# Softmax sums of eight head pairs inverted together, and transposing loads in place of TensorE transposes, in a two-layer kernel

**Profiler page.** How to read it: one execution, slowest core, us unless ns; L and a number is a source line. 1 busy time by engine, 2 the same in 40 slices (tenths; PEclk the granted TensorE clock), 3 DMA queues, 4 the chain that set the end, 5 groups by cost and what they waited for, 6 DMA issues and landing times.

```text
span 2326.9 us, 33750 instructions; the slowest of 8 cores (2301.8 to 2326.9 us)
## 1 busy us (share of the span) xinstructions
PE 1643.0 (71%) x10259; PEld 780.2 (34%) x10259; DVE 1759.5 (76%) x1578; ACT 1225.2 (53%) x1770; POOL 1167.4 (50%) x561
## 2 busy tenths in 40 slices
PE   1215767667676635877867777777739999967999
PEld 0103434333333323333422222222214444453444
DVE  6868999999999966999789887877756777760111
ACT  1526676665545523555468889899943444430000
POOL 5067788888888841444534444444423555540000
PEclk9756777878879876888957778888869999988999
DMA  5415100141010047885533333333346222115342
GB/s 147 135 47 91 37 19 28 28 91 37 19 37 19 19 118 155 175 171 147 114 81 77 87 83 95 82 86 83 91 107 193 73 73 72 52 53 151 131 144 89
DMA packets 217185, 205.84 MB, mean 88 GB/s; under 512 B 113457, under 2 KB 177522, under 8 KB 216882
## 3 DMA queue, kind: packets, MB, share of 16 engines
q1 hardware_dynamic: 195234, 193.81, 30.3%
q0 software_dynamic: 20912, 8.72, 3.3%
q10 hardware_dynamic: 864, 1.15, 0.1%
HBM read 145.71 MB, written 58.26 MB: 88 GB/s over the span
## 4 chain that ended last, share of the span: by engine, by line
PE 37%; DVE 21%; ACT 12%; issue 11%; DVEq 6%; DMA 6%; POOL 3%; POOLq 2%; SPq 1%; ACTq 1%
PE ps L1380 12%; DVE h_s L698 11%; PE ps L1477 6%; ACT prob L1276 5%; PE ps L1228 4%; PE ps L1206 3%; PE ps L1481 2%; POOL hc_s L712 2%; DMA swp<-raw 2%; ACT dA_s L628 2%; PE ps L797 2%; POOLq L209 2%; PE ps L536 1%; DVEq L1299 1%; DVEq L739 1%
## 5 line engine op out<-in xcount | busy, mean ns | idle before, releaser
L712 POOL TENSOR_TENSOR hc_s<-h_s,C_b 128x1024 bf16<-128x1024 f32 x256 | 549.7, 2147 | 115.5 <-DVE h_s L698 89.6
L1276 ACT ACTIVATE prob<-ps,shf_s 128x512 bf16<-128x512 f32 (+3 forms) x640 | 357.8, 647 | 75.0 <-PE ps L1206 35.3
L628 ACT ACTIVATE dA_s<-delta_b,w_acol 128x1024 bf16<-128x1024 bf16 x256 | 291.3, 1141 | 136.1 <-DVE h_s L698 135.1
L751 POOL TENSOR_TENSOR q_v<-q_v,q_rs 128x1024 f32<-128x1024 f32 (+1 forms) x84 | 193.4, 2302 | 312.9 <-DVE q_rs L743 312.8
L787 POOL TENSOR_TENSOR q_w<-q_r,q_ns 128x1024 bf16<-128x1024 bf16 (+1 forms) x132 | 246.9, 1871 | 199.5 <-DVE q_r L770 199.5
L536 PE MATMUL ps<-diag,uT_s 128*128 128x128 bf16 x2048 | 189.2, 247 | 208.2 <-DVE h_s L698 206.0
L698 DVE TENSOR_TENSOR_SCAN h_s<-dA_s,carry,ps 128x1024 f32<-128x1024 bf16 x128 | 289.6, 2322 | 8.3 <-PE ps L536 7.9
L698 DVE TENSOR_TENSOR_SCAN h_s<-dA_s,ps 128x1024 f32<-128x1024 bf16 x128 | 282.8, 2264 | 16.0 <-PE ps L536 14.4
L536 PEld LDWEIGHTS ps<-diag,uT_s 128*128 128x128 bf16 x2048 | 148.8, 111 | 334.7 <-issue 331.7
L1228 PE MATMUL ps<-prob,v_s 128*64 128x512 bf16 (+3 forms) x640 | 145.0, 448 | 81.7 <-ACT av_s L1262 81.5
L1380 PE MATMUL ps<-wg_b,xqT 128*128 128x512 bf16 (+1 forms) x768 | 169.8, 364 | 27.8 <-DMA xqT<-xq_scr 22.4
(11 more groups left out here) (138 smaller groups left out, 2800.8 us busy)
## 6 DMA issues: line engine op xcount, KB each, us to landing
q_v<-w_gate SPq DMA_DIRECT2D x22, 512.0 KB, 4.1
q_v<-w_up SPq DMA_DIRECT2D x22, 512.0 KB, 4.1
hq_t<-hq_scr SPq DMA_DIRECT2D x16, 704.0 KB, 4.3
hq_scr<-hT SPq DMA_DIRECT2D x80, 128.0 KB, 1.8
xa<-x SPq DMA_DIRECT2D x16, 512.0 KB, 8.6
C_b<-c_scr SPq DMA_DIRECT2D x32, 256.0 KB, 6.8
xp_s<-x SPq DMA_DIRECT2D x16, 512.0 KB, 4.3
x_scr<-xp_s SPq DMA_DIRECT2D x16, 512.0 KB, 3.2
```

The costliest lines, as they stand in the source:

```text
L628: act.activation(slot(t["dA_s"], s % 3, HF), slot(t["delta_b"], u % 2, HF), Act.Exp, scale=t["w_acol"][:, dc * 16 + n:dc * 16 + n + 1]).th ...
L712: pool.tensor_tensor(slot(P.t["hc_s"], s % 5, HF), slot(P.t["h_s"], s % 3, HF), slot(P.t["C_b"], n, HF), Alu.mult).then_inc(P.sem("sc_hc"), 1)
L751: pool.tensor_tensor(blocks(slot(P.t["q_v"], k % 3, 1024)[:, 0:w], w), blocks(src, w), rs, Alu.mult).then_inc(P.sem("q_v"), 1)
L1276: act.activation(slot(P.t["prob"], (2 * V + hh) % 8, 512)[:, lo:512], P.bank(2 * (V % 2) + hh)[:, lo:512], Act.Exp, bias=P.t["shf_s"][:, c ...
```

**Timings so far.**

| what | value |
| --- | --- |
| time, median of 3 | 2324.21 us (2322.75 to 2324.22) |
| profiled execution, its own time | 2328.65 us |
| its span, slowest core | 2326.9 us (cores 2301.8 to 2326.9) |
| attention, about | 1148 to 1729 us, 581 us |
| gate and up, about | 1729 to 2067 us |
| TensorE busy | 1643.0 us (71%) |
| VectorE busy | 1759.5 us (76%) |
| ScalarE busy | 1225.2 us (53%) |
| GpSimd busy | 1167.4 us (50%) |
| DMA packets | 217185, of them 113457 under 512 B |

**Computes.**

```python
def fp4_linear(x, w):
    xq = fp4_quant_dequant(x)      # blocks of 16 along the last dim: scale by max/6, round to a grid of 8
    wq = fp4_quant_dequant(w)
    return jnp.einsum('bsk,nk->bsn', xq, wq)
...
attn = softmax(causal(q @ k.T / 8))                    # 16 heads of 64
out = (attn @ v).reshape(b, n, 1024) @ w_o
h = silu(fp4_linear(x, w_gate)) * fp4_linear(x, w_up)  # 2816 wide
x = x + out + fp4_linear(h, w_down)
```

**Patch.** The product with ones is replaced by one with a comb: a 128x64 slice of a matrix that is one in a single column, so that head pair dc's sums land in row dc of each half of bank 6, and a chunk's eight pairs gather in one bank. VectorE inverts that bank once a chunk. TensorE then spreads each pair's row of inverses over 64 rows by an f32 product with a picking matrix, and VectorE multiplies the copied values by it, eight groups later than before. The values of odd and even groups go to two banks. Quantised tiles are stored as they are, in rows, and every load of them (x, the three weights, h) becomes a transposing DMA; `q_turn`, its copies and their buffers go. The rounded tile `q_r` is f32 in place of bf16, and the gate and up stage has three sets of banks in place of two.

```diff
@@ quantised tiles
-def q_turn(P, pe, k, w, bank):
-    pe.wait_ge(P.sem("q_done"), k + 1)
-    ...
-    for i in range(w // 128):
-        mm = pe.transpose(bank.bitcast(BF16)[:, i * 128:(i + 1) * 128], ...)
-    mm.then_inc(P.sem("q_turned"), 1)
...
 def call_store(P, sp, k):
-    sp.wait_ge(P.sem("q_evicted"), k + 1)
-    sp.dma_start(out=scr[o // 128:(o + w) // 128].rearrange("k p m -> p k m")[:, :, i * 128:(i + 1) * 128],
-                 in_=slot(P.t["wT"], k % 2, 1024)[:, 0:w]...)
+    sp.wait_ge(P.sem("q_done"), k + 1)
+    sp.dma_start(out=P.d["xq_scr" if src == "xn" else WSCR[src]][i * 128:(i + 1) * 128, o:o + w],
+                 in_=slot(P.t["q_w"], k % 3, 1024)[:, 0:w]).then_inc(P.sem(f"q_out{k % 3}"), 16)
...
 def step_scalar(P, act, p):
-        act.copy(slot(P.t["wT"], k % 2, 1024)[:, 0:w],
-                 call_bank(P, k).bitcast(BF16)[:, 0:w]).then_inc(P.sem("q_evicted"), 1)
@@ attention
 def att_av(P, pe, g, V, kt):
-    if kt == 0 and g >= 1:
-        pe.wait_ge(P.sem("at_taken"), g)
+    if kt == 0 and g >= 2:
+        pe.wait_ge(P.sem("at_taken"), g - 1)
+    if kt == 0 and dc == 0:
+        pe.wait_ge(P.sem("at_inverted" if c else "at_consts"), max(c, 1))
-            w = t["v_s"][:, at:at + 64] if b == 0 else t["c_ones128"][:, 0:64]
-            mm = pe.matmul(P.bank(4 + b)[64 * hh:64 * hh + 64, lo:512], w, prob, ...)
+        pe.matmul(P.bank(4 + g % 2)[64 * hh:64 * hh + 64, lo:512], t["v_s"][:, at:at + 64], ...)
+    for hh in range(2):
+        mm = pe.matmul(P.bank(6)[64 * hh:64 * hh + 64, lo:512], t["c_comb"][:, 7 - dc:71 - dc],
+                       slot(t["prob"], (2 * V + hh) % 8, 512)[:, lo:512],
+                       start=(dc == 0 and kt == 0), stop=(dc == 7 and kt == 4 * c + 3))
+def att_spread(P, pe, g):
+    pe.wait_ge(P.sem("at_inverted"), g // 8 + 1)
+    if g >= 1:
+        pe.wait_ge(P.sem("at_norm"), g if g <= 24 else max(24, g - 3))
+    for hh in range(2):
+        r = slice(64 * hh, 64 * hh + 8)
+        mm = pe.matmul(spread_bank(P, g)[64 * hh:64 * hh + 64, :], P.t["c_pick"][r, dc * 64:dc * 64 + 64], P.t["rcp_s"][r, :],
+                       start=True, stop=True)
+    mm.then_inc(P.sem("at_spread"), 1)
 def att_tensor(P, pe):
+            if g >= 8 and kt == 2 * (g // 8 + 1):
+                att_spread(P, pe, g - 8)
+    for g in range(24, 32):
+        att_spread(P, pe, g)
 def att_take(P, act, g):
-    act.copy(slot(P.t["av_s"], g % 2, 1024), P.bank(4, 2)).then_inc(P.sem("at_taken"), 1)
+    act.copy(slot(P.t["av_s"], g % 8, 512), P.bank(4 + g % 2)).then_inc(P.sem("at_taken"), 1)
+def att_invert(P, dve, c):
+    dve.wait_ge(P.sem("at_av"), unit0(8 * c + 7) + 4 * (c + 1))
+    if c >= 1:
+        dve.wait_ge(P.sem("at_spread"), 8 * c)
+    dve.reciprocal(P.t["rcp_s"][:], P.bank(6)).then_inc(P.sem("at_inverted"), 1)
 def att_norm(P, dve, g):
-    dve.reciprocal(P.t["rcp_s"][:], av[:, 512:1024])
-    dve.drain()
-    dve.tensor_tensor(P.t["avT"][...], av[:, 0:512], P.t["rcp_s"][:], Alu.mult)
+    dve.wait_ge(P.sem("at_spread"), g + 1)
+    dve.tensor_tensor(P.t["avT"][...], slot(P.t["av_s"], g % 8, 512), spread_bank(P, g), Alu.mult)
@@ gate and up, down
 def slice_load(P, sp, s):
-        sp.dma_start(out=slot(P.t[tile], s % 2, 4096)..., in_=P.d[scr].rearrange("kc p m -> p kc m")[:, :, o:o + w])
+        sp.dma_start_transpose(out=slot(P.t[tile], s % 2, 4096)..., in_=P.d[scr][o:o + w, :])
 def gu_sync(P, sp):
+        sp.dma_start_transpose(out=P.t["xqT"][:]...[:, :, g * 512:(g + 1) * 512],
+                               in_=P.d["xq_scr"][g * 512:(g + 1) * 512, :])
+        sp.dma_start_transpose(out=slot(P.t["wd_b"], i, 11264)..., in_=P.d["wd_scr"][:, 1408 * i:1408 * i + 1408])
     for k in range(NU):
-        hT_store(P, sp, k)
+        hq_store(P, sp, k)
 def gu_tensor(P, pe):
-                if jj == 1 and k >= 3:
-                    q_turn(P, pe, QH + k - 3, hw(k - 3), P.bank(4 + (k - 3) % 2))
-                for b, tile in ((i % 2, "wg_b"), (2 + i % 2, "wu_b")):
+                for b, tile in ((i % 3, "wg_b"), (3 + i % 3, "wu_b")):
 def down_sync(P, sp):
-        sp.dma_start(out=slot(P.t["hq_t"], tt % 3, 2816)..., in_=P.d["hq_scr"][tt])
+        sp.dma_start_transpose(out=slot(P.t["hq_t"], tt % 3, 2816)..., in_=P.d["hq_scr"][tt * 128:(tt + 1) * 128, :])
```

More of the change, by code:

```diff
@@ L112 @@
 DRAM_SPECS = [
-    ("c_scr", (16, T), BF16), ("x2_scr", (T, DM), F32), ("xq_scr", (8, 128, T), BF16),
+    ("c_scr", (16, T), BF16), ("x2_scr", (T, DM), F32), ("xq_scr", (T, DM), BF16),
     ("cos_scr", (NH, 2, 32, T), BF16), ("sin_scr", (NH, 2, 32, T), BF16),
-    ("wg_scr", (8, 128, IF), BF16), ("wu_scr", (8, 128, IF), BF16), ("wd_scr", (22, 128, DM), BF16),
-    ("hq_scr", (NT, 128, 22, 128), BF16),
+    ("wg_scr", (IF, DM), BF16), ("wu_scr", (IF, DM), BF16), ("wd_scr", (DM, IF), BF16),
+    ("hq_scr", (T, IF), BF16),
 ]
@@ L147 @@
     ("xn2T", 128, 8 * T, BF16, 12 * K), ("xc", 128, 8 * DM, F32, 44 * K), ("xn2b", 128, 4 * DM, BF16, 76 * K),
-    ("q_v", 128, 3 * 1024, F32, 177 * K), ("q_sq", 128, 2 * 1024, F32, 189 * K), ("q_r", 128, 2 * 1024, BF16, 197 * K),
-    ("q_w", 128, 3 * 1024, BF16, 201 * K),
+    ("q_w", 128, 3 * 1024, BF16, 173 * K), ("q_v", 128, 3 * 1024, F32, 179 * K), ("q_sq", 128, 2 * 1024, F32, 191 * K),
+    ("q_r", 128, 2 * 1024, F32, 199 * K),
     ("qT", 128, 8 * T, BF16, 44 * K), ("kT", 128, 8 * T, BF16, 76 * K), ("v_s", 128, 16 * 1024, BF16, 108 * K),
@@ L156 @@
     ("swp", 128, 2 * HF, BF16, 169 * K), ("sq_s", 128, 2 * HF, BF16, 1280), ("nm", 128, 128, F32, 5376),
-    ("avT", 128, 8 * T, BF16, 12 * K), ("prob", 128, 4 * 1024, BF16, 141 * K), ("av_s", 128, 2 * 1024, F32, 149 * K),
-    ("rcp_s", 128, 512, F32, 157 * K),
-    ("wT", 128, 2 * 1024, BF16, 173 * K),
+    ("avT", 128, 8 * T, BF16, 12 * K), ("prob", 128, 4 * 1024, BF16, 141 * K), ("av_s", 128, 8 * 512, F32, 149 * K),
+    ("rcp_s", 128, 512, F32, 165 * K), ("c_pick", 128, 512, F32, 167 * K), ("c_comb", 128, 72, BF16, 169 * K),
     ("xqT", 128, 8 * T, BF16, 44 * K), ("wg_b", 128, 2 * 4096, BF16, 76 * K), ("wu_b", 128, 2 * 4096, BF16, 92 * K),
-    ("hh_s", 128, 3 * 1024, F32, 108 * K), ("g_s", 128, 2 * 512, F32, 120 * K), ("hT", 128, 3 * 1024, BF16, 124 * K),
-    ("wd_b", 128, 22 * 1024, BF16, 130 * K),
+    ("hh_s", 128, 3 * 1024, F32, 108 * K), ("g_s", 128, 3 * 512, F32, 120 * K),
+    ("wd_b", 128, 22 * 1024, BF16, 126 * K),
     ("hq_t", 128, 3 * 2816, BF16, 44 * K), ("x2_t", 128, 3 * DM, F32, 61 * K), ("wo_b", 128, 8 * 1024, BF16, 177 * K),
@@ L785, in q_scale_back, with outs @@
     if k >= 3:
-        pool.wait_ge(P.sem("q_turned"), k - 2)
+        pool.wait_ge(P.sem(f"q_out{k % 3}"), 16 * (k // 3))
     pool.tensor_tensor(blocks(slot(P.t["q_w"], k % 3, 1024)[:, 0:w], w),
                        blocks(slot(P.t["q_r"], k % 2, 1024)[:, 0:w], w), ns, Alu.mult).then_inc(P.sem("q_done"), 1)
-def q_turn(P, pe, k, w, bank):
-    pe.wait_ge(P.sem("q_done"), k + 1)
-    if k >= 2:
-        pe.wait_ge(P.sem("q_evicted"), k - 1)
-    for i in range(w // 128):
-        mm = pe.transpose(bank.bitcast(BF16)[:, i * 128:(i + 1) * 128],
-                          slot(P.t["q_w"], k % 3, 1024)[:, i * 128:(i + 1) * 128], P.t["c_identb"][:])
-    mm.then_inc(P.sem("q_turned"), 1)
+def outs(i, n):
+    return len(range(i, n, 3))
 def call_v(P, k):
@@ L840, in step_sync @@
         call_load(P, sp, p + 1)
-    if 4 <= p:
-        call_store(P, sp, p - 4)
+    if 3 <= p < NQ + 3:
+        call_store(P, sp, p - 3)
 def xn_scalar(P, act, k):
@@ L1028, in qkv_tensor @@
             qk_norms(P, pe, m - 4)
-        for p in qkv_steps(m):
-            step_tensor(P, pe, p)
         if m == 41:
@@ L1182, in att_steps @@
 def att_steps(g):
-    return range(steps_upto(g - 1) if g else KD, steps_upto(g) if g < 31 else NQ + 4)
+    return range(steps_upto(g - 1) if g else KD, steps_upto(g) if g < 31 else NQ + 3)
 def att_units(g):
@@ L1219, in att_av, with spread_bank @@
     pe.wait_ge(P.sem("at_exp"), 2 * V + 2)
-    if kt == 0 and g >= 1:
-        pe.wait_ge(P.sem("at_taken"), g)
+    if kt == 0 and g >= 2:
+        pe.wait_ge(P.sem("at_taken"), g - 1)
+    if kt == 0 and dc == 0:
+        pe.wait_ge(P.sem("at_inverted" if c else "at_consts"), max(c, 1))
     lo = first_query(c, kt)
[L1223 to L1226, removed]
-            w = t["v_s"][:, at:at + 64] if b == 0 else t["c_ones128"][:, 0:64]
-            mm = pe.matmul(P.bank(4 + b)[64 * hh:64 * hh + 64, lo:512], w, prob,
-                           start=(kt == 0), stop=(kt == 4 * c + 3))
-    mm.then_inc(P.sem("at_av"), 1)
+    for hh in range(2):
+        at = kt * 1024 + (2 * dc + hh) * 64
+        pe.matmul(P.bank(4 + g % 2)[64 * hh:64 * hh + 64, lo:512], t["v_s"][:, at:at + 64],
+                  slot(t["prob"], (2 * V + hh) % 8, 512)[:, lo:512], start=(kt == 0), stop=(kt == 4 * c + 3))
+    for hh in range(2):
+        mm = pe.matmul(P.bank(6)[64 * hh:64 * hh + 64, lo:512], t["c_comb"][:, 7 - dc:71 - dc],
```

(134 more changed lines are left out.)

9 lines of the change are left out of this document (removed).

**Predicted.** The prediction saw no single engine full in attention and TensorE without gaps in gate and up. It summed 2324 - 85 (attention) - 21 (gate and up) - 10 (before attention) + 40 (transposing loads) = 2248 us, range 2165 to 2345.

**Outcome.** Run time went down by 4.6%.

The kernel takes 2219.32 us (median), against 2324.22 us for the kernel before on the same chip: ratio 0.9541, 95% interval 0.9523 to 0.9558.

A forecast was written before the change was run, and what follows sets the result against it.

The forecast's parts named there:

- the main term: Attention: ScalarE, VectorE and TensorE each lose work, none of them full; of 581 us, 85 expected to go, net.
- TensorE's wait of 81.5 us for the copy that frees its banks: Attention: TensorE waited 81.5 us for the copy freeing its only bank of weighted values; two banks in turn should remove it.
- 64 f32 products of 1 to 2 us: Attention: products spreading the inverses, estimated at two to four times a bf16 one's 481 ns, eat most of the transposes' gain.
- The inversions and the last eight pairs: Attention: TensorE waits four times for an inversion of some 3.3 us; last eight pairs normalised serially at the end, about 10 us.
- 21 us would come back from the transposes in the gate and up stage: Gate and up: 32 matmuls take 6.91 of a 7.35 us period, the rest mostly transposes; 48 periods give back about 21 us.
- 40 us would be lost to the transposing loads: Gate and up: 13.8 MB of transposing loads ahead of the first store, at a rate nearer to plain loads, lose 40 us.
- a slow bound of 57 GB/s: Gate and up loads: at the fine store's 57 GB/s, stores queue behind 250 us of loads, about 2400 us; slower 0.19.
- The stage before attention would gain 10 us from wider stores: Before attention: some 10 us gained from wider stores, whose queue the stage's small swaps share.
- The time by that page, 2208 us: Whole kernel: if transposing DMAs are as fast as regular ones, nothing is lost to the loads, about 2208 us.

**Why the prediction was right, and where a step was off.**

The forecast was 2248 us, range 2165 to 2345, and the kernel takes 2219. The direction and the main term held.

The main cause of the gain is attention: from its first exponential to the fence it fell from 562.0 to 477.5 us, 84.5 of the 107.6 us of the span. The forecast was 85. It came from two engines that were both well filled, one behind the other: between the first and the last exponential ScalarE was busy 87% and VectorE 82% of the time. ScalarE's copies of the tiles that TensorE had transposed made it late with the squares of the quantising steps, and VectorE stood 65.9 us waiting for them. With the new way of storing and loading tiles alone, and the old softmax, that wait fell to 0.8 us, the exponentials' stretch from 555.4 to 507.4 us, and VectorE was busy 96% of it; 63 ScalarE copies added to the finished kernel, 66.4 us of work, cost 53.1 us again. The second half came when the comb, which gathers eight pairs' sums in one bank, took 28 of VectorE's 32 reciprocals away (107.0 us of busy time became 13.4): 32 reciprocals added to the finished kernel cost 41.5 us before the last exponential and 18.3 from there to the fence, and the second to fourth chunk of 512 queries took the times that they take with the old softmax.

- **TensorE's wait of 81.5 us for the copy that frees its banks "should go" with two banks in turn, as a gain.** The wait went, but it was no gain by itself. With the old reciprocals in place, a second pair of banks took the wait away and left the exponentials' stretch at 508.4 us against 507.4; TensorE waited for exponentials instead. Only with VectorE relieved did the hand-over count: with that wait put back into the finished kernel, attention took 20.7 us more. The forecast did not say that these gains hang on each other, and it does not show how its 85 us add up; that they came within 1 us is partly luck.
- **64 f32 products of 1 to 2 us would eat most of what the transposes on TensorE gave.** They show as 128 records, busy 41.8 us in all against 43.8 for the 480 recorded 128x128 transposes in attention, so they eat nearly all of that. One costs less than forecast: 0.65 us on that average, and 0.83 us in the last eight pairs' spreads, 16 products in 13.31 us.
- **The inversions and the last eight pairs cost some 10 us at the end.** The stretch from the last exponential to the fence grew from 6.6 to 18.7 us, by 12.1. TensorE waited for an inversion twice and not four times, 6.7 us in all.
- **21 us would come back from the transposes in the gate and up stage.** The period of 32 matmuls went from 7.35 to 6.98 us on the stretch without gaps, 18 us over 48 periods. From the first to the last product, in a run where no late store makes TensorE stand (below), it is 311.6 us against 333.9 before: 22 us, of transposes and the third set of banks together.
- **40 us would be lost to the transposing loads. This is the term that was mis-sized: it measured about 9.** The stage got 13.2 us shorter where 19 longer follows from 40 less 21; with 22 us given back by the products, 9 were lost. The loads did become slower: the last of their 13824 KB (14.2 million bytes) landed 75.7 us after the first was issued, 187 GB/s, against 51.6 us for the plain loads, 274 GB/s. But most of these 24 us ran behind TensorE's products. The first 3 MB kept the first product waiting 17.4 us from the first issue, against 16.5 (medians over the eight cores 18.2 and 14.0). And the first store of h, which SyncE issues behind all of these loads, left TensorE standing once, for 8.24 us (2.0 to 8.2 over the cores), after GpSimd had waited 16.7 us for that store to free its buffer. With the two loads of w_down moved behind later stores this stand was gone, and the stage's products up to the first of the down stage took 332.8 us in place of 341.9 (medians over the cores 332.5 and 337.8), so that part of the price was 5 to 9 us. The forecast had leaned on a slow bound of 57 GB/s from a store in 256-byte pieces, but a store of the same 256 KB in whole rows lands hardly faster (median 4.3 us for wg_scr after, 4.7 before), so the bound was the time of one short transfer and no rate.
- **The stage before attention would gain 10 us from wider stores.** It gained next to nothing: the swaps land in 2.4 us (median) before and after. On the slowest core the first exponential comes 3.6 us sooner because the scan starts some 5 us sooner, with nothing there changed; from the end of the scan to the first exponential the medians over the cores are 327.0 us before and 325.2 after.
- **The down stage was not in the sum.** It gave 6.3 us: the load of w_o behind the fence took 20.8 us in place of 27.2, and TensorE's wait for it fell from 15.3 to 4.5 us; why the load was faster was not tried. Here the transposing loads cost once more, unseen: the first tile of h landed 10.5 us after its issue in place of 5.6, within the time that w_o took anyway.

The total missed by 29 us, about as much as the loads were overpriced; the 6 us by which the stage before attention stayed short of its 10 and the 6 of the down stage cancel.

The Trainium skill, page "Advanced Engine Details and Errata", section "X-Bar Transpose (TRN2)", says that transposing DMAs are as fast as regular ones. The trace does not agree for these loads, 187 against 274 GB/s. The time by that page, 2208 us, comes near to the measured one all the same, since most of what the loads lost was hidden behind TensorE's products.

Left open: chunk 2 gave only 7.5 us where its neighbours gave 22 and 31, and no run separates why; on the core where it was shortest, 100.4 us, TensorE was granted 0.80 of its clock, on the others, 102.7 to 104.6 us, 0.71 to 0.75, which is a lead and no proof. Nor is it shown how much of the first half of the gain is TensorE's, which had stood 35.2 us before its transposes in attention.

**What to carry to other kernels.**

A long wait in a trace is a gain only if the engine that waits, or the one it feeds, sets the pace: with the old reciprocals, 88.9 us of TensorE's waiting for a copy were worth nothing while VectorE was 96% busy; with the new ones, 58.7 us of it were worth 20.7. When two engines of a pipeline are both near full, take work off both in one change, and expect each half to look like half of the gain. A load that becomes a transposing one holds its issuing engine until shortly before it lands (10.97 us of 13.7 for 2816 KB, 3.1 of 5.2 for 704 KB here), so stores that others wait for should stand ahead of it in that engine's order. A rate that falls costs only where something waits for the bytes: 24 us more of loading cost about 9.

**What the runs showed of the hardware that was not expected.**

- With one load of 704 KB every 13 us or so, a transposing one held SyncE 3.11 us (median) where the plain one held it 0.32, though it landed little later (5.2 us against 4.3). In the crowd of loads at the start of gate and up the plain ones held it too: 15.42 us for four of 1 MB and 8.26 us for two of 2816 KB, against 21.19 and 31.97 us for the transposing ones. The two loads of 2816 KB took 16.30 and 15.63 us of SyncE in that crowd, and 11.30 and 10.97 us when they were issued later.
- "HBM read" on the profile's page fell from 145.71 to 112.68 MB while the queue's bytes stayed 193.81 MB. The difference, 33.03 MB, is the size of x, the three weights and h in bf16 (4.19 + 17.30 + 11.53): by its size, that figure leaves out what transposing loads read. The packets under 512 bytes rose from 113457 to 158289 with them, although the stores in 256-byte pieces are gone.
- In the first chunk of attention TensorE was busy 43.57 of 45.30 us and still was granted 0.50 of its clock, the 1.2 GHz level; in the last chunk, busy 139.00 of 175.30 us, it had 0.88 on average. What held it at the lower level there is not shown.
